# A two-layer gated network with paged attention on one core: the first layers and the attention in one block, router logits packed, first loads cut into four pairs

## The chip, the cores and the metric

The kernel runs on one core of one Trainium2 chip. The time is the device time of one execution in microseconds (us). The engines are PE (TensorE: matrix products, which it writes to PSUM only), DVE (VectorE), ACT (ScalarE), POOL (GpSimd) and SP (SyncE, which here only issues DMAs). SBUF is the on-chip working memory, PSUM the eight banks that PE writes, DRAM the memory off the core. Each engine runs its own queue in order; engines wait for each other by counting semaphores.

## What is computed

The input x has 8 sequences of 128 tokens with 512 features. Two residual steps follow each other (the reference, cut):

```python
x = x + _L0_ffn_ref(_L0_cond_ref(x, ...), ...)
x = x + _L1_ffn_ref(_L1_cond_ref(x, ...), ...)
# _L0_cond: base = x W^T; logits = x Wr^T + 5 * one_hot(language); top 2, softmax -> gates of 8 experts
#           out = base + 2 * sum_e gate_e * (x A_e^T) B_e^T               (rank 16 per expert)
# _L0_ffn : base = x W^T + b; probs = softmax(x R^T + r) over 15 routes, the 8 best mapped to 8 experts
#           out = base + 2 * sum_e w_e * (x A_e^T) B_e^T
# _L1_cond: q, k, v = x Wq^T, x Wk^T, x Wv^T; rmsnorm and rotary positions on q and k; 512 cached keys
#           from pages plus 128 new ones, masked by length; softmax(q k^T) v; times Wo^T
# _L1_ffn : gate network with layer norm, top 2 of 8 experts with a capacity, base + gated low-rank part
```

## The kernel before

Features lie on the 128 partitions, tokens along the free axis, in two halves of 512 tokens. Every matrix operand is split into a high part (rounded by ACT's copy) and a low part (the difference, by DVE or POOL), and `mm3` (from L285) makes three products of a pair: high x high (L287), high x low (L288), low x high (L289), each with 512 moving columns unless told otherwise.

The program has three blocks with a barrier between them.

**The first block** (`first_block`, from L461) does the two layers of step L0. SP loads the first layer's weights in one DMA of 1,280 KB (`load_w`, L495), then its expert matrix, the router weights, x in two halves (L502) and small inputs. When the first layer's weights are split (semaphore `split_w`), it loads the second layer's weights into the same buffer, and then the first eight chunks of the attention weights (`att_w`, 2,560 KB) into the tile `prob`. A layer on PE (`layer_tensor`, L350 on) is: `hidden(0)` (12 products), `logits(0)` and `logits(1)` (12 each), `hidden(1)` (12), `turn_logits` (8 transposes); then `base(0, o)` for four output blocks o (12 products each, with `turn_gates(0)` ahead of the last), `experts(0, o)` (3 products each), and the same for half 1, in which `base(1, o)` and `experts(1, o)` alternate. On the way DVE turns the logits into gates (`top2_gates`, L425 on, or the softmax from L639), widens them (`widen_gates`, L457), and PE transposes them (L341). `layer_gated_vector` multiplies the hidden values by the gates (L395), ACT copies the high part (L410), DVE subtracts for the low part `b_hg_lo` (L397), and only then may `experts` run. The second layer's weights are split by ACT (L572, L573) and POOL (L543, L545).

Beside this the block makes two tables in DRAM: masks, by POOL (L222; mask b waits until mask b-2 is stored), and rotary sines and cosines. For these DVE works out and folds angles (`Tables.angles`, L185 to L202), ACT takes the sines (L212, L213), and DVE multiplies (`Tables.tables`, L228 to L237). The result x1 of the second layer is split and stored to DRAM (`x1_split`).

**The second block** (`attention`, from L685) starts after the barrier. ACT and DVE split the eight chunks of the first weight group (L881, L966), then 64 steps (8 key heads x 8 sequences) follow in a software pipeline: each step computes scores of step i, projects q, k and v of step i+1, and sums values and the output product of step i-1. The body is written out by hand for each engine (`body(i, prev, cur, nxt)`); `Step(-1)` is the prologue that only projects for step 0, `Step(0)` has no predecessor, and from `Step(1)` on the loop runs. In a step POOL gathers key pages by indirect DMA (L802), splits the next weight chunk (L809), and takes part in rotation and normalisation.

**The third block** (`last_layer`, from L1224) does the last gated layer. Its vector chain for the gate network runs through L1309 to L1322, then PE transposes (L1356). POOL adds the two parts of x1 (L1265) as soon as their 16 loads have landed.

```python
def mm3(pe, out, lhs, rhs, start, stop):
    pe.matmul(out, lhs[0], rhs[0], start=start, stop=False)
    pe.matmul(out, lhs[0], rhs[1], start=False, stop=False)
    return pe.matmul(out, lhs[1], rhs[0], start=False, stop=stop)
```

Of the kernel before, what the change touches and what calls it, by code (L numbers as in the profile page):

```python
# [31 lines left out]
P = 128  # L32
# [85 lines left out]
class Ahead:  # L118


    def __init__(self, sb):
        self.xs = [sb(f"xs{p}", [P, 2 * DM], F32R) for p in range(2)]
        self.page_row = sb("page_row", [P, SEQS * KT], I32)
        self.page_in, self.row_of = sb("page_in", [P, SEQS * KT], I32), sb("row_of", [P, SEQS * KT], I32)
        self.head_no = sb("head_no", [P, KVH * KT], I32)


def build(nc, t):
    top = ExitStack()
    with top:  # L130
# [10 lines left out]
        first_block(nc, t, ps, cst, ones, prob, ahead, x1_split, rope_tab, mask_tab)  # L141
        att = top.enter_context(nc.sbuf_tensor("att", [P, SEQS, DM], F32))
# [3 lines left out]
        attention(nc, t, ps, cst, prob, ahead, w_hi, w_lo, x1_split, rope_tab, mask_tab, att)  # L146
# [3 lines left out]
class Tables:  # L150
# [28 lines left out]

    def angles(self, dve, link):  # L180

        shape = [P, SEQS, 64]
        ang, cosr, turns = self.sin, self.cos, self.turns
# [9 lines left out]
        for part in (TWO_PI_1, TWO_PI_2, TWO_PI_3):  # L193
            link(dve.scalar_tensor_tensor(out=ang[:, :, :], in0=turns[:, :, :], scalar=-part, in1=ang[:, :, :],
                                          op0=ALU.mult, op1=ALU.add))
        below_pi = float(np.float32(3.1415925))
# [44 lines left out]
class Layer:  # L241


    def __init__(self, sb, name, routes, placed=None):
# [3 lines left out]
        self.route_hi, self.route_lo = (sb(name + n, [P, CT, routes], F32R) for n in ("_route_hi", "_route_lo"))  # L248
# [9 lines left out]
class Work:  # L258


    def __init__(self, sb, sem, name):
        self.hid = sb(name + "_hid", [P, 2, HALF])
        self.gate = sb(name + "_gate", [P, SEQS, EXP])
        self.gate_wide = sb(name + "_gate_wide", [P, SEQS, P])
        self.hg = sb(name + "_hg", [P, 2, HALF])
        self.hg_hi, self.hg_lo = sb(name + "_hg_hi", [P, 2, HALF], F32R), sb(name + "_hg_lo", [P, 2, HALF], F32R)
# [29 lines left out]
class LayerTensor:  # L296
# [6 lines left out]
    def hidden(self, h):  # L303

        L, a = self.L, slice(DM, DM + P)
        for c in range(CT):
            ins = mm3(self.pe, self.ps[:, 4 + h, :], (L.w_hi[:, c, a], L.w_lo[:, c, a]),
                      (self.x_hi[h][:, c, :], self.x_lo[h][:, c, :]), c == 0, c == CT - 1)
        ins.then_inc(self.wk.hid_done, 1)

    def logits(self, h):
# [3 lines left out]
        for c in range(CT):  # L315
            ins = mm3(self.pe, self.ps[0:L.routes, 7 - h, :], (L.route_hi[:, c, :], L.route_lo[:, c, :]),
                      (self.x_hi[h][:, c, :], self.x_lo[h][:, c, :]), c == 0, c == CT - 1)
        ins.then_inc(self.wk.logits_wide, 1)

    def turn_logits(self):  # L320

        n = self.L.routes
# [30 lines left out]
def layer_tensor(pe, k, ps, ident, x_hi, x_lo, L, wk, ident_in=None):  # L353

    part = LayerTensor(pe, k, ps, ident, x_hi, x_lo, L, wk)
    pe.wait_ge(wk.inputs_ready, 2 * k + 1)
    pe.wait_ge(wk.split_w, 2 * k + 2)
    if k:
        pe.wait_ge(wk.hid_copied, 2 * k)
    part.hidden(0)  # L360
# [13 lines left out]
    for o in range(CT):  # L374
        if o == CT - 1:
            part.turn_gates(0)
        base(0, o)
    for o in range(CT):
        part.experts(0, o, o)
    for o in range(CT):  # L380
# [5 lines left out]
    part.experts(1, CT - 1, CT - 1)  # L386

# [25 lines left out]
def layer_logits_scalar(act, k, ps, L, wk):  # L413
# [3 lines left out]
    for h in range(2):  # L417
        act.wait_ge(wk.logits_wide, 2 * k + h + 1)
        act.activation(wk.hg[0:L.routes, h, :], ps[0:L.routes, 7 - h, :], ACT.Copy).then_inc(wk.logits_copied, 1)
# [41 lines left out]
def first_block(nc, t, ps, cst, ones, prob, ahead, x1_split, rope_tab, mask_tab):  # L461
    ident, iota = cst[:, C_ID:C_ID + P], cst[:, C_IOTA:C_IOTA + EXP]
    with ExitStack() as ctx:
        sb = lambda n, s, d=F32: ctx.enter_context(nc.sbuf_tensor(n, s, d))
        sem = lambda n: ctx.enter_context(nc.semaphore(n))
        x = sb("x", [P, CT, TOK])


        first, second, other = ([sb(f"split{i}_{n}", [P, CT, HALF], F32R) for n in ("hi", "lo")] for i in range(3))
        x_hi, x_lo = zip(first, second)  # L470
        y_hi, y_lo = zip(first, other)
        raw_w = sb("raw_w", [P, CT, DM + P])
        raw_b = sb("raw_b", [P, DM])
        tab = Tables(sb, sem, cst, rope_tab, mask_tab)
        L = [Layer(sb, "cond0", EXP), Layer(sb, "ffn0", NR1)]
        wk = Work(sb, sem, "b0")
        lang, lang_f = sb("lang", [P, SEQS], I32), sb("lang_f", [P, SEQS])
        base_b, route_b = sb("base_b", [P, CT]), sb("route_b", [P, NR1])
        emap, emap_f = sb("emap", [P, NR1], I32), sb("emap_f", [P, NR1])
        onehot = sb("onehot", [P, EXP, NR1])  # L480
        lg0, bias0 = sb("lg0", [P, SEQS, EXP]), sb("bias0", [P, SEQS, EXP])
        t2 = top2_buffers(sb, "t2")
        lg1, pr1, rest1 = (sb(n, [P, SEQS, NR1]) for n in ("lg1", "pr1", "rest1"))
        st1 = sb("st1", [P, 3, SEQS])
        best1 = sb("best1", [P, SEQS, 8])
        spread = sb("spread", [P, SEQS, EXP, NR1])
        s_x, s_w, s_small = [sem("x_in0"), sem("x_in1")], [sem("w_in0"), sem("w_in1")], sem("small_in")
        x_hi_done, w_hi_done, chain, exp_in, exp_out, stored, group_in, x1_lo_done, route_in, pages_in, page_rows, half_stored, ahead_in = (
            sem(n) for n in ("x_hi_done", "w_hi_done", "chain", "exp_in", "exp_out", "stored", "group_in", "x1_lo_done", "route_in", "pages_in", "page_rows", "half_stored", "ahead_in"))
        block = ctx.enter_context(nc.Block())  # L490

        @block.sync
        def _(sp):
            def load_w(k):
                sp.dma_start(raw_w[:, :, :], t[L[k].name + "_w"]).then_inc(s_w[k], 16)  # L495
                sp.dma_start(raw_b[:, :], t[L[k].name + "_lb"]).then_inc(s_w[k], 16)

            load_w(0)
            for k in range(2):
                sp.dma_start(L[k].route_w[:, :, :], t[L[k].name + "_route"]).then_inc(route_in, 16)  # L500
            for h in range(2):
                sp.dma_start(x[:, :, halves(h)], t["x"][:, :, halves(h)]).then_inc(s_x[h], 16)  # L502
            for dst, src in ((lang[:, :], t["lang"]), (base_b[:, :], t["ffn0_b"]), (route_b[:, :], t["ffn0_route_b"]),
                             (emap[:, :], t["emap"])):
                sp.dma_start(dst, src).then_inc(s_small, 16)
            tab.load(sp, t)
            for dst, src in ((ahead.page_in, "pages"), (ahead.row_of, "row_of"), (ahead.head_no, "head_no")):
                sp.dma_start(dst[:, :], t[src]).then_inc(pages_in, 16)
# [971 lines left out]
```

## Time and profile before

| | |
|---|---|
| median of 3 runs | 1306.6 us (1305.71 to 1310.45) |
| profiled execution, its own time | 1305.91 us |
| its span, first to last instruction | 1303.8 us |
| mean granted TensorE clock | 0.985 of 2.4 GHz |
| busy | PE 1250.1 us (96%), DVE 930.9 (71%), ACT 845.1 (65%), POOL 845.2 (65%) |
| DMA | 149.60 MB, mean 115 GB/s |

2.1 us of the profiled execution's time lie around its span. PE is the busiest engine; the profile's slices show it below 90% in the first, in the third and fourth, and in the last two of the 40 slices (32.6 us each).

### The profile page before, as it was taken

The numbers are of one execution on the slowest core, as the hardware profiler recorded it, in microseconds if no ns is written. First come the engines' busy times: TensorE is split into PE (matmuls) and PEld (weight loads), VectorE is DVE, ScalarE is ACT, GpSimd is POOL, SyncE is SP. The second block draws the span as 40 slices with busy tenths as digits, with TensorE's granted clock in tenths as the row PEclk, the third lists the DMA queues.
The fourth block names the chain that finished last, engine by engine and source line by source line (L and its number), as shares of the span: only waits on it lengthen the run. The fifth ranks groups of instructions, "written<-read, shape, count | busy, mean of one in ns | idle before, by whom it ended". The sixth has DMA issues, their size and how long they took to land. (4 is left out here: it accounts for less than half of the span.)

```text
span 1303.8 us, 27975 instructions
## 1 busy us (share of the span) xinstructions
PE 1250.1 (96%) x7280; PEld 1077.8 (83%) x7280; DVE 930.9 (71%) x2086; ACT 845.1 (65%) x2123; POOL 845.2 (65%) x982
## 2 busy tenths in 40 slices
PE   5994899999999999999999999999999999999969
PEld 3783788888888888888888888888888888888747
DVE  6464677777777777777777777777777777777664
ACT  4223677777777777776777777777777776777510
POOL 3505777777777777777777777777777777777130
PEclk9996899999999999999999999999999999999989
DMA  8245333333333333333333333333333323332051
GB/s 291 75 129 182 107 102 117 117 117 121 121 111 118 109 102 112 117 116 121 116 115 114 102 104 119 115 120 121 119 112 115 105 100 117 116 121 77 1 133 65
DMA packets 77267, 149.60 MB, mean 115 GB/s; under 512 B 10816, under 2 KB 31680, under 8 KB 76992
## 3 DMA queue, kind: packets, MB, share of 16 engines
q1 hardware_dynamic: 64960, 115.80, 26.8%
q0 software_dynamic: 12288, 33.57, 8.1%
q8 instruction: 10, 0.16, 0.0%
q14 instruction: 9, 0.07, 0.0%
HBM read 138.32 MB, written 11.01 MB: 115 GB/s over the span
## 5 line engine op out<-in xcount | busy, mean ns | idle before, releaser
L802 POOL DMA_INDIRECT kv<-in_kv,rows x256 | 260.9, 1019 | 107.3 <-POOL rows L797 52.9
L985 DVE CUSTOM_DVE_ANT_0 prob<-ps,mask,r_q 128x640 f32<-128x640 f32 x256 | 225.2, 880 | 87.1 <-PE ps L289 83.9
L892 ACT ACTIVATE prob<-prob,top 128x640 f32<-128x640 f32 x256 | 210.7, 823 | 103.5 <-DVE top L985 103.3
L888 ACT ACTIVATE pt_hi<-ps 128x512 fp32r<-128x512 f32 x320 | 191.6, 599 | 121.4 <-PE ps L1092 121.4
L974 DVE TENSOR_TENSOR pt_lo<-ps,pt_hi 128x512 fp32r<-128x512 f32 x320 | 220.1, 688 | 65.0 <-ACT pt_hi L888 60.9
L1092 PE MATMUL ps<-cst,prob 128*128 128x128 f32 x1280 | 192.3, 273 | 2.3 <-DVE prob L1001 2.2
L287 PE MATMUL ps<-w_hi,xs 128*128 (+1 forms) x512 | 180.2, 352 | 13.7 <-DVE w_lo L966 12.0
L1092 PEld LDWEIGHTS ps<-cst,prob 128*128 128x128 f32 x1280 | 158.0, 141 | 37.9 <-DVE prob L1001 1.6
L287 PE MATMUL ps<-kt_hi,qt_hi 128*128 128x320 f32 x512 | 179.9, 351 | 1.4 <-DVE kt_lo L1051 1.0
L289 PE MATMUL ps<-w_hi,xs 128*128 (+1 forms) x512 | 175.1, 342 | 0.0
L288 PE MATMUL ps<-w_lo,xs 128*128 (+1 forms) x512 | 174.2, 340 | 0.0
L289 PE MATMUL ps<-kt_hi,qt_lo 128*128 128x320 f32 x512 | 158.6, 310 | 0.0
L288 PE MATMUL ps<-kt_lo,qt_hi 128*128 128x320 f32 x512 | 157.8, 308 | 0.0
L1128 PE MATMUL ps<-pt_lo,v_hi 128*128 128x512 f32 x320 | 127.7, 399 | 0.6 <-DVE pt_lo L974 0.6
L1126 PE MATMUL ps<-pt_hi,v_lo 128*128 128x512 f32 x320 | 126.0, 394 | 0.0
L1125 PE MATMUL ps<-pt_hi,v_hi 128*128 128x512 f32 x320 | 126.0, 394 | 0.0
L287 PEld LDWEIGHTS ps<-w_hi,xs 128*128 128x128 f32 x512 | 97.5, 190 | 28.0 <-DVE w_lo L966 12.4
L1001 DVE TENSOR_SCALAR prob<-prob,inv 128x640 f32<-128x640 f32 x192 | 115.0, 599 | 6.8
L289 PEld LDWEIGHTS ps<-w_hi,xs 128*128 128x128 f32 x512 | 97.4, 190 | 11.7
L1135 PE MATMUL ps<-w_hi,ot_hi 128*128 (+1 forms) x256 | 106.2, 415 | 0.8 <-ACT ot_hi L942 0.8
L288 PEld LDWEIGHTS ps<-w_lo,xs 128*128 128x128 f32 x512 | 97.9, 191 | 8.6
L842 POOL TENSOR_TENSOR v_lo<-kv,v_hi 128x640 fp32r<-128x640 f32 x64 | 100.7, 1573 | 4.2 <-ACT v_hi L919 4.2
(239 smaller groups left out, 2830.3 us busy)
## 6 DMA issues: line engine op xcount, KB each, us to landing
xs<-x_split SPq DMA_DIRECT2D x64, 512.0 KB, 3.2
mask<-mask_tab SPq DMA_DIRECT2D x64, 320.0 KB, 3.9
w_raw<-in_att_w SPq DMA_DIRECT2D x63, 320.0 KB, 2.8
rope<-rope_tab SPq DMA_DIRECT2D x64, 256.0 KB, 3.6
kv<-in_kv,rows POOLq DMA_INDIRECT x256, 3.0
prob<-in_att_w SPq DMA_DIRECT2D x1, 2560.0 KB, 12.5
mask_tab<-mask_part SPq DMA_DIRECT2D x8, 320.0 KB, 2.3
x<-in_x SPq DMA_DIRECT2D x2, 1024.0 KB, 8.2
```

The source lines that it names most:

```text
L287: pe.matmul(out, lhs[0], rhs[0], start=start, stop=False)
L288: pe.matmul(out, lhs[0], rhs[1], start=False, stop=False)
L289: return pe.matmul(out, lhs[1], rhs[0], start=False, stop=stop)
L802: pool.indirect_dma_start(kv[p][:, j, :], None, t["kv"], bass.IndirectOffsetOnAxis(ap=rows[p][:, j:j + 1], axis=0)).then_inc(kv_in[p], 16)
L888: act.activation(out, ps[:, bank, 0:width], ACT.Copy).then_inc(hi_done, 1)
L892: act.activation(prob[:, i.parity, h, :], prob[:, i.parity, h, :], ACT.Exp, bias=top[:, h:h + 1], scale=-1.0, accum_out=den[:, h:h + 1]).t ...
L974: dve.tensor_tensor(out, ps[:, bank, 0:width], hi_part.bitcast(F32), ALU.subtract).then_inc(lo_done, 1)
L985: dve.tensor_tensor_reduce(prob[:, p, h, :].rearrange("p (a k) -> p a k", a=2), ps[:, BANK_S + 2 * (h % 2):BANK_S + 2 * (h % 2) + 2, 0:KEY ...
L1092: ins = pe.transpose(ps[:, bank, n * P:n * P + P], block_ap, ident)
L1125: pe.matmul(out, v_hi[v][:, j, :], p_hi, start=(j == 0), stop=False)
L1126: pe.matmul(out, v_lo[v][:, j, :], p_hi, start=False, stop=False)
L1128: pe.matmul(out, v_hi[v][:, j, :], p_lo, start=False, stop=(j == KT)).then_inc(pv_done, 1)
```

## The change

1. One block holds the first layers and the attention. The code of the first layers becomes a class `FirstLayers`, whose methods `sync`, `gpsimd`, `scalar`, `vector`, `tensor` run at the head of the attention block's engine programs. Its layer weights and split x lie in the attention's weight tiles.
2. The second half of the second layer is spread over the prologue: before the first projection PE runs `base(1, 0)`, the gate transposes and `base(1, 1)`; the four `finish_tensor` parts stand between the steps of the prologue; DVE and ACT have matching parts. The projections of steps 0 and 1 read x1 from SBUF, not from DRAM.
3. The low parts of the first eight weight chunks are made by POOL; ACT makes the high parts five and three at a time inside the layers. The clearing of `att` on POOL moves from the prologue to the end of step 0.
4. `logits` puts high and low router weights side by side as one stationary operand: 8 products in place of 12 per half, twice the rows, which `layer_logits_joined` adds on DVE. The last layer uses it too.
5. The first layer's weights and the first half of x come in four pairs of pieces, each split as it lands; `hidden(0)` of the first layer waits piece by piece. PE first runs 12 products of a tile of ones.
6. In the first layer the folding of the angles (`fold_angles`) and the sines stand behind the gates, not ahead of the logits.

```diff
-        first_block(nc, t, ps, cst, ones, prob, ahead, x1_split, rope_tab, mask_tab)
...
+            first = FirstLayers(nc, t, sem, ps, cst, ones, prob, ahead, (w_hi, w_lo), w_hi_done, x1_split, rope_tab, mask_tab)
...
     def logits(self, h):
...
-            ins = mm3(self.pe, self.ps[0:L.routes, 7 - h, :], (L.route_hi[:, c, :], L.route_lo[:, c, :]),
-                      (self.x_hi[h][:, c, :], self.x_lo[h][:, c, :]), c == 0, c == CT - 1)
+            for part in (self.x_hi, self.x_lo):
+                ins = self.pe.matmul(self.ps[0:2 * L.routes, 7 - h, :], L.route_both[:, c, :], part[h][:, c, :],
+                                     start=(c == 0 and part is self.x_hi), stop=(c == CT - 1 and part is self.x_lo))
...
+def layer_logits_joined(dve, out, ps, routes):
+
+    both = ps[:, 7, 0:2 * SEQS * routes].rearrange("p (b s e) -> p b e s", b=SEQS, s=2)
+    return dve.tensor_reduce(out, both, AX.X, ALU.add)
...
+    def sync(self, sp):
...
+        for c in range(CT):
+            sp.dma_start(self.raw_w[:, c, :], t["cond0_w"][:, c, :]).then_inc(self.s_w0[c], 16)
+            sp.dma_start(self.x[:, c, halves(0)], t["x"][:, c, halves(0)]).then_inc(self.s_x0[c], 16)
...
+        sp.dma_start(self.x[:, :, halves(1)], t["x"][:, :, halves(1)]).then_inc(self.s_x1, 16)
+        sp.dma_start(self.raw_b[:, :], t["cond0_lb"]).then_inc(self.s_b0, 16)
...
+        sp.wait_ge(self.wk.split_w, 2)
+        sp.dma_start(self.raw_w[:, :, :], t["ffn0_w"]).then_inc(self.s_w1, 16)
...
+    def scalar(self, act):
...
+        layer_hidden_scalar(act, 0, ps, wk)
+        self.tab.sines(act)
+        act.wait_ge(self.s_w1, 32)
+        act.activation(L[1].w_hi, self.raw_w[:, :, :], ACT.Copy).then_inc(self.lw_hi_done, 1)
+        act.activation(L[1].b_hi, self.raw_b[:, :], ACT.Copy).then_inc(self.lw_hi_done, 1)
+        for h in range(2):
+            layer_gated_scalar(act, 0, h, wk)
...
+        act.wait_ge(self.group_in, 16)
+        group_hi(range(0, 5))
...
+    def vector(self, dve):
...
+        widen_gates(dve, wk)
+        self.tab.fold_angles(dve, link)
+        for h in range(2):
+            layer_gated_vector(dve, 0, h, ps, wk)
...
+    def tensor(self, pe):
+        wk = self.wk
+        pe.wait_ge(self.chain, 1)
+        for b in range(12):
+            pe.matmul(self.ps[:, 0, 0:P], self.ones[:, :], self.ones[:, :], start=True, stop=True)
...
+        self.last.base(1, 0, LAST_BANK[0])
+        self.last.turn_gates(1)
+        pe.wait_ge(wk.bank_free, 8 + LAST_BANK[1] + 1)
+        self.last.base(1, 1, LAST_BANK[1])
+        pe.wait_ge(self.x1_lo_done, CT)
+
+    def finish_tensor(self, pe, part):
+
+        if part == 0:
+            pe.wait_ge(self.wk.bank_free, 8 + LAST_BANK[2] + 1)
+            self.last.base(1, 2, LAST_BANK[2])
+        elif part == 1:
+            for o in range(3):
+                self.last.experts(1, o, LAST_BANK[o])
+        elif part == 2:
+            pe.wait_ge(self.wk.gated, 4)
+            self.last.base(1, 3, LAST_BANK[3])
+        else:
+            self.last.experts(1, 3, LAST_BANK[3])
...
             gather(Step(0), range(KT))
...
+            for w in range(SEQS):
+                at = slice(w * CHUNK, (w + 1) * CHUNK)
+                pool.wait_ge(w_hi_done, w + 1)
+                pool.tensor_tensor(w_lo[:, at], first.group[:, w, :], w_hi[:, at].bitcast(F32), ALU.subtract).then_inc(w_lo_done, 1)
...
             dve.wait_ge(wk.logits_done, 1)
...
-            link(dve.tensor_tensor(hid[:, :, :], ps[:, 7, 0:SEQS * GH].rearrange("p (b e) -> p b e", b=SEQS), row(0), ALU.add))
+            link(layer_logits_joined(dve, hid[:, :, :], ps, GH))
+            link(dve.tensor_tensor(hid[:, :, :], hid[:, :, :], row(0), ALU.add))
```

Three places show how the instructions move. First ACT in the first layer, from the router's logits to the gated values (`b_hg` holds the logits, then the gated hidden values; `raw_w` is the second layer's weight as loaded). Before:

```order
L212 ACTIVATE sin<-sin 128x512
L213 ACTIVATE cos<-cos 128x512
L419 ACTIVATE b_hg<-ps 8x512 x2
L566 ACT_TABLE_LOAD
L566 ACTIVATE t_small<-t_small 128x8
L405 ACTIVATE b_hid<-ps 128x512 x2
L572 ACTIVATE ffn_w_hi<-raw_w 128x2560
L573 ACTIVATE ffn_b_hi<-raw_b 128x512
L410 ACTIVATE b_hg_hi<-b_hg 128x512
```

With the change:

```order
L446 ACTIVATE b_hg<-ps 16x512 x2
L604 ACTIVATE t_small<-t_small 128x8
L432 ACTIVATE b_hid<-ps 128x512 x2
L229 ACT_TABLE_LOAD
L229 ACTIVATE sin<-sin 128x512
L230 ACTIVATE cos<-cos 128x512
L608 ACTIVATE w_hi<-raw_w 128x2560
L609 ACTIVATE w_hi<-raw_b 128x512
L437 ACTIVATE b_hg_hi<-b_hg 128x512
```

The two sines went from ahead of the logits to behind the hidden values, and the second layer's weights and the high part of the gated values now stand behind them.

Second POOL, from the second layer's weights to the first rotation of the attention (`kv` are the gathered pages, `q_b` the rotated queries). Before:

```order
L543 TENSOR_TENSOR ffn_w_lo<-raw_w,ffn_w_hi 128x2560
L545 TENSOR_TENSOR ffn_b_lo<-raw_b,ffn_b_hi 128x512
L463 UNCONDITIONAL_BRANCH
L788 UNCONDITIONAL_BRANCH
L790 MEMSET minus_half 128x4
L797 TENSOR_TENSOR rows<-page_row,head_no 128x4
L802 DMA kv<-in_kv,rows 128x256 x4
L816 MEMSET att 128x4096
L829 TENSOR_TENSOR q_b<-q_raw,rope 128x512
```

With the change:

```order
L577 TENSOR_TENSOR w_lo<-raw_w,w_hi 128x2560
L579 TENSOR_TENSOR w_lo<-raw_b,w_hi 128x512
L898 MEMSET minus_half 128x4
L905 TENSOR_TENSOR rows<-page_row,head_no 128x4
L910 DMA kv<-in_kv,rows 128x256 x4
L923 TENSOR_TENSOR w_lo<-prob,w_hi 128x640 x8
L937 TENSOR_TENSOR q_b<-q_raw,rope 128x512
```

The barrier's branches and the clearing of `att` are gone from here, and eight subtractions of 640 columns came in.

Third PE in the attention's prologue, from the end of the projection of k and v to the first scores (`split_other` is a half of the second layer's input). Before:

```order
L289 MATMUL ps<-w_hi,xs 128x256
L1092 MATMUL ps<-cst,q_a 128x128 x4
L1195 MATMUL ps<-cst,kv 128x128 x4
L1210 MATMUL ps<-cst,k_a 128x128
L287 MATMUL ps<-kt_hi,qt_hi 128x320
```

With the change (the first rows, and then the rows around the last transpose):

```order
L305 MATMUL ps<-b_hg_hi,w_hi 128x512
L306 MATMUL ps<-b_hg_lo,w_hi 128x512
L307 MATMUL ps<-b_hg_hi,w_lo 128x512
L1213 MATMUL ps<-cst,q_a 128x128 x4
L1322 MATMUL ps<-cst,kv 128x128 x4
L305 MATMUL ps<-split_other_hi,w_hi 128x512
```

```order
L307 MATMUL ps<-split_other_hi,w_lo 128x512
L1339 MATMUL ps<-cst,k_a 128x128
L305 MATMUL ps<-b_hg_hi,w_hi 128x512
L306 MATMUL ps<-b_hg_lo,w_hi 128x512
L307 MATMUL ps<-b_hg_hi,w_lo 128x512
L305 MATMUL ps<-kt_hi,qt_hi 128x320
```

Products of the second layer's second half now stand between the transposes of the prologue.

## Rows read from the trace of the kernel before

**Rows 1.** Busy by stage: stretch, length, busy us (instructions) of each engine, clock, DMA, GB/s

```profile
13.98:57.36 43.38, 43.38 (x184) 32.28 (x185) 23.62 (x70) 14.88 (x22) 27.51 (x15) 1.00 0.43 158
57.36:98.28 40.92, 40.91 (x185) 30.40 (x183) 24.94 (x63) 8.22 (x15) 0.00 (x0) 1.00 0.43 126
...
110.25:142.58 32.33, 22.10 (x98) 17.94 (x99) 15.93 (x33) 15.08 (x45) 26.05 (x31) 0.76 0.41 139
142.58:1236.00 1093.42, 1089.68 (x6550) 955.53 (x6549) 820.81 (x1827) 785.65 (x2005) 778.42 (x928) 1.00 0.33 110
```

The engines stand in the order PE products, PE weight loads, DVE, ACT, POOL; the clock is a share of 2.4 GHz.

**Rows 2.** Timeline, PE's first product of the attention: start, us, engine, line, [idle before <-releaser]

```profile
110.25 0.80 PE L287 MATMUL ps<-w_hi,xs 128*128 128x512 f32 x1 [11.98 <-DVE w_lo L966]
```

**Rows 3.** Timeline of the start: ACT on the second half of x, PE's products

```profile
12.72 2.18 ACT L555 ACTIVATE split_hi<-x 128x512 fp32r<-128x512 f32 x4
...
13.98 0.77 PE L287 MATMUL ps<-split_hi,cond_w_hi 128*128 128x512 f32 x1 [13.98 <-DVE cond_b_lo L606]
...
19.67 0.44 PE L288 MATMUL ps<-split_lo,cond_route_hi 128*8 128x512 f32 x1
...
27.59 0.40 PE L289 MATMUL ps<-split_hi,cond_w_lo 128*128 128x512 f32 x1
```

**Rows 4.** Timeline of the first layer: angles, gates, sines, second layer's weights, products

```profile
22.30 0.43 DVE L197 TENSOR_SCALAR sin<-sin 128x512 f32<-128x512 f32 x1
...
33.92 0.69 DVE L457 COPY b_gate_wide<-b_gate 128x1024 f32<-128x1024 f32 x1
...
24.87 0.63 ACT L212 ACTIVATE sin<-sin 128x512 f32<-128x512 f32 x1 [8.67 <-DVE cos L202]
...
32.35 2.35 ACT L572 ACTIVATE ffn_w_hi<-raw_w 128x2560 fp32r<-128x2560 f32 x1
34.58 0.64 ACT L573 ACTIVATE ffn_b_hi<-raw_b 128x512 fp32r<-128x512 f32 x1
...
37.00 0.60 PE L341 MATMUL ps<-cst,b_gate_wide 128*128 128x128 f32 x4
...
40.23 0.40 PE L287 MATMUL ps<-b_hg_hi,cond_b_hi 128*128 128x512 f32 x1
```

**Rows 5.** Timeline: second layer's weights loaded and split; DVE and PE in half 1

```profile
13.86 0.33 SPq L495 DMA_DIRECT2D raw_w<-in_ffn_w  x1
...
42.35 5.73 POOL L543 TENSOR_TENSOR ffn_w_lo<-raw_w,ffn_w_hi 128x2560 fp32r<-128x2560 f32 x1
48.03 1.75 POOL L545 TENSOR_TENSOR ffn_b_lo<-raw_b,ffn_b_hi 128x512 fp32r<-128x512 f32 x1
...
47.86 0.77 DVE L397 TENSOR_TENSOR b_hg_lo<-b_hg,b_hg_hi 128x512 fp32r<-128x512 f32 x1 [0.70 <-ACT b_hg_hi L410]
...
48.99 0.39 PE L287 MATMUL ps<-b_hg_hi,cond_b_hi 128*128 128x512 f32 x1
```

**Rows 6.** Timeline of the second layer's gates; then two lines' durations, ns min/median/max

```profile
76.41 0.69 DVE L457 COPY b_gate_wide<-b_gate 128x1024 f32<-128x1024 f32 x1
...
77.72 0.60 PE L341 MATMUL ps<-cst,b_gate_wide 128*128 128x128 f32 x4
...
L809 POOL TENSOR_TENSOR w_lo<-w_raw,w_hi x63: 1560/1579/1592, 129.8 to 1201.0; 128x640 f32 x60, 128x640 fp32r<-128x640 f32 x3
...
L1001 DVE TENSOR_SCALAR prob<-prob,inv x192: 552/555/1731, 127.5 to 1224.9; 128x640 f32<-128x640 f32 x192
```

**Rows 7.** Timeline of the last layer; last a group of the page: busy, mean ns, idle before

```profile
1258.39 0.42 DVE L1320 TENSOR_TENSOR ghid<-ghid,small 128x256 f32<-128x256 f32 x1
1258.85 8.93 DVE L1321 TENSOR_TENSOR ghid<-ghid,small 128x256 f32<-128x256 f32 x1
...
1283.26 0.17 DVE L1332 TENSOR_SCALAR allowed<-ps 128x16 f32<-128x16 f32 x1 [3.02 <-PE ps L1369]
...
1258.69 8.80 POOL L1265 TENSOR_TENSOR x<-x,prob 128x4096 f32<-128x4096 f32 x1 [0.80 <-DMA prob<-x_split]
...
L974 DVE TENSOR_TENSOR pt_lo<-ps,pt_hi 128x512 fp32r<-128x512 f32 x320 | 220.1, 688 | 65.0 <-ACT pt_hi L888 60.9
```

More of the change, by code:

```diff
@@ L682, with attention @@
 SPARE = slice(KEYS // 2, KEYS // 2 + P)
-def attention(nc, t, ps, cst, prob, ahead, w_hi, w_lo, x1_split, rope_tab, mask_tab, att):
+def attention(nc, t, ps, cst, prob, ahead, w_hi, w_lo, w_hi_done, w_lo_done, x1_split, rope_tab, mask_tab, att, first):
     ident = cst[:, C_ID:C_ID + P]
@@ L771, in body @@
                 if not nxt:
+                    return
+                if not prev and not cur:
+                    sp.wait_ge(first.wk.gated_lo, 4)
+                    sp.wait_ge(w_lo_done, 7)
+                    load_w(Step(8))
+                    load_mask(Step(0))
+                    sp.wait_ge(first.half_stored, 16 * 2 * CT)
                     return
@@ L868, in body @@
                     gather(m, range(KT - 2, KT) if cur else range(KT))
+                if cur and not prev:
+                    pool.wait_ge(first.x1_lo_done, 2 * CT)
+                    pool.memset(att[:, :, :], 0.0).then_inc(cleared, 1)
             run(pool, body)
@@ L957, in body @@
                     act.activation(kt_hi[:, CACHE:KEYS], ps[:, BANK_KN, SPARE], ACT.Copy).then_inc(kn_hi_done, 1)
+                if not cur and nxt:
+                    first.finish_scalar(act)
             run(act, body)
@@ L1017, in body @@
                                       cosine, ALU.mult).then_inc(q_cos, 1)
+                if not cur and nxt:
+                    first.finish_vector(dve, 0)
                 if prev:
@@ L1057, in body @@
                                       ALU.subtract).then_inc(kn_lo_done, 1)
+                if not cur and nxt:
+                    first.finish_vector(dve, 1)
                 if prev:
@@ L1076, in project @@
             def project(n, base, at, width, out, done):
+                held_back = isinstance(n.trip, int) and n.off < 2
                 for c in range(CT):
[L1078 removed]
+                    if held_back:
+                        x = [part[0][:, c, n.off * P:n.off * P + P] for part in (first.x1_hi, first.x1_lo)]
+                    else:
+                        x = xs[n.parity][:, c * P:c * P + P], xs[n.parity][:, DM + c * P:DM + c * P + P]
                     w = [part[:, ds(base + (at + c * width), width)] for part in (w_hi, w_lo)]
@@ L1196, in body @@
                     ins.then_inc(kc_turned, 1)
+                    if not cur:
+                        first.finish_tensor(pe, 2)
                 if prev:
```

540 lines of the change are left out of this document (287 added, 253 removed).

## The prediction

> **What bounds the kernel now.** I read the busy times by stage first. In the loop of the attention PE is busy for 1089.68 of 1093.42 us at the full granted clock, and the change takes nothing out of a step there [rows 1]. What can be won lies around the loop. In the two first layers PE is busy throughout [rows 1], from 13.98 us on [rows 3], so what counts there is how many products PE runs, at which clock, and whether a new wait opens. Then PE idles 11.98 us until the attention's first product at 110.25 [rows 2], and in the 32.33 us of the prologue and step 0 it is busy for only 22.10 at a granted clock of 0.76, a mix of its two levels; POOL is the busiest engine of that stretch, with 26.05 us without the issue of its gathers [rows 1]. The timeline of the last layer shows one more hole: a DVE instruction of 256 columns takes 8.93 us, while its twin ahead of it took 0.42 [rows 7].
>
> Two prices of PE serve below. From 13.98 to 19.67 stand 13 products, 0.438 us each (the low level, 1.2 GHz); from 19.67 to 27.59 there are 34, 0.233 each (the high one, 2.4 GHz) [rows 3]. The gap is 0.205 per product.
>
> **The start.** The twelve products of ones and the four pairs bring `hidden(0)` forward, but the logits still wait for the second half of x. ACT began to split that at 12.72, in 2.18 us for four copies [rows 3]; the 256 KB expert matrix now comes behind it, for which I take 0.7 off. So 12.0 + 2.2 + one subtraction of 0.7 [rows 7] gives 14.9. After it come 16 logits products in place of 24, and 12 of `hidden(1)`. Between the end of `hidden(0)`, some 11 us, and 14.9 PE idles, so I let the first 13 run at the low level: 5.7 + 15 x 0.233 = 9.2, the end at 24.1. Before, it was 27.59 + 0.3. So 3.8 us are won here; 6.6 if the clock is up all the while, 0.7 if it stays down.
>
> **First layer, a new wait.** Folding and sines now stand behind the gates. Gates were done at 34.61 and PE wanted them at 37.00, and the gated values at 40.23 [rows 4]. All this moves 3.8 earlier, the gates 0.3 less for the added sum: gates at 31.1, PE ready for the gated values at 36.4. But ACT's copy of the gated values now queues behind the fold (22.30 to 24.87, 2.57 us), two sines (some 1.15), the weights (34.58 - 32.35 = 2.23) and 0.64 for the expert matrix [rows 4]: 31.1 + 6.6 = 37.7, then 0.70 and 0.69 for high and low part [rows 5] make 39.1. PE waits 2.7.
>
> In half 1 the low part `b_hg_lo` came 7.6 after 40.23 [rows 4, 5], hence now at 46.7. POOL's subtraction of the second layer's weights took 42.35 to 48.08 [rows 5]. Its start hangs on masks that wait in the DMA queue behind loads issued at 13.86 [rows 5]; these now go at 15.5, behind the split of x's second half, so the subtraction runs from 44.0 to 49.7. The rows show that DVE does not read two SBUF tiles beside such an instruction: the 256 columns took 8.93 beside POOL's 8.80 [rows 7], and at 47.86 DVE's 0.77 stretched POOL's next one to 1.75 [rows 5]. So `b_hg_lo` ends at 50.4, and PE takes up the product that stood at 48.99 [rows 5] 1.4 later. The layer ends **1.4 us later** than before; what the start won is gone. (Not held, it would be 1.1 earlier.)
>
> **Second layer.** Eight products fewer, 1.9. Before, the gates were ready at 77.10 and PE at 77.72 [rows 6]; by the sums so far PE is ready at 77.2. New beside this chain are eight POOL subtractions of 1.58 each [rows 6], which DVE used to make behind the barrier, 12.6 together. Five fall on the rotary tables ahead of the gates, three on the gates. Most instructions there read two SBUF tiles and follow one another with a gap in which POOL can slip in. The cost is between 0 and 12.6. The normalising instruction of the loop, exposed to POOL in the same way, has a median of 0.555 and a maximum of 1.731 [rows 6], so holds are rare there; but in the loop POOL has no run of splits. I take half, 6.2: gates at 83.1, a wait of 5.9. The Trainium skill (SBUF — State Buffer, Who interferes with whom) says that a VectorE instruction with two SBUF inputs and a GpSimd one that reads SBUF block each other for the whole instruction, whichever issues first winning. By that rule taken at each of the eight the time would be 6.4 above mine, 1288; by the median row it would be 8.4 below, 1273.
>
> After 5.9 us of idling I let one run of 12 be at the low level. From 83.1: gate transposes 0.35, `base(0, 3)` 5.25, experts 2.8, `base(1, 0)` 2.8, transposes 0.35, `base(1, 1)` 2.8: the projection starts at 97.5.
>
> **The boundary.** It started at 110.25 [rows 2], so 12.7 are won: the barrier, the way of x1 through DRAM, and the split of eight chunks are gone, and 36 products (8.4) of the second layer moved behind the projection. There they lie beside a chain of ACT, POOL and DVE that took 12.95 from projection to scores, with PE busy for 8.45 at the mixed clock; at the high level the projections take 4.2 and the fillers 8.4, so that the chain hardly grows. Of the 32.33 us to step 1 [rows 1] I change nothing, since POOL's chain through step 0 sets them. The clearing of `att` now follows it and delays POOL's next chunk; PE does not wait for that soon. SP's stores of x1 lie beside step 0.
>
> **The last layer.** The logits lose 8 products (1.85), of which 0.2 goes to the wait for the second half's split, and the added sum of 512 PSUM columns costs 0.72 (0.69 [rows 7] and a gap). So the chain is 0.9 earlier: the instruction of 8.93 would start at 1257.95, take 0.42, and its successor would start at 1258.4. POOL's add waits for its last load and starts at 1258.69 [rows 7], 0.3 behind. Then DVE is not held: 9.4 us, and some 2.2 as PE, without the idling, runs 8 transposes and 6 products at the high level. **11.6 us** up to 1283.26 [rows 7]; 0 if POOL comes first.
>
> **Sum.** 1305.91 - 12.7 - 11.6 = 1281.6, against the profiled execution's own time. The median of the runs is 0.7 above it; I leave that out: **1281.5 us**. A measurement of this kernel can tell some 0.5%, 6.5 us, from no change.
>
> **Rivals.** (1) POOL's add still wins in the last layer. The margin is 0.3 us, and the landing of 16 loads can move by that. All else as forecast: 1293. (2) Nothing holds DVE in the first layers and the clock is up at the start. Then the start's 6.5 less the wait of 2.7 stay, the logits give 1.9, the second layer has no wait, and the projection starts at 77.72 - 5.7 + 11.9 = 83.9: with the last layer free 1305.9 - 26.3 - 11.6 = 1268. The median of 0.555 speaks for it, the 8.93 against it. (3) The change doesn't do what it says: the late products do not fill holes but queue ahead of the chain, as DVE's three residual sums stand ahead of the rotated key. That is 8.4 back: 1290. (4) Slower: the clock. Each wait inside the layers (pieces of x, 2.7, some 3, 5.9) may drop PE to the low level, after which 13 products cost 0.205 more each. I count two such drops. If PE stayed low through the layers, 154 products beyond those would cost 31.5 and put it above 1313; that is nearly half of the products of both layers, and the granted clock of 1.00 in these stretches [rows 1] speaks against it.
>
> **Chances.** Forecast 0.47 (its own range 1274 to 1287, from the holds of 0 to 12.6 and the clock at the start), rival 1 0.33, rival 2 0.12, rival 3 0.05, rival 4 0.03. The range from 1271 to 1297 holds the first two with their bounds and the third, and leaves out 2 in 10. Faster by over 0.5%: 0.94; within: 0.03 (rivals 1 and 3 together); slower: 0.03.
>
> **What would show it.** In the changed profile: PE's first logits at about 14.9, with product spacing of 0.44 or 0.23; a wait of PE of 2 to 3 us for the gated values of the first layer, released by ACT or DVE; `b_hg_lo` of half 1 lengthened beside POOL's 2560 columns; table and gate instructions of the second layer lengthened towards 1.6 us; the first projection near 97.5; the successor of the two additions in the last layer ahead of POOL's add, with no DVE instruction of 8 us. I am wrong if the first projection starts before 88 or after 104, if the loop's step grows, or if the last layer keeps its long instruction.

## The result and the profile after

| | before | changed |
|---|---|---|
| median | 1306.15 us (4 runs, 1305.18 to 1310.45) | 1286.7 us (4 runs, 1285.68 to 1288.24) |
| ratio | | 0.9852, 95% interval 0.9839 to 0.9865 |
| profiled execution, its span | 1305.91, 1303.8 us | 1288.24, 1286.2 us |
| mean granted clock | 0.985 | 0.987 |
| busy: PE, DVE, ACT, POOL | 1250.1, 930.9, 845.1, 845.2 us | 1247.3, 933.6, 844.8, 858.4 us |

The change is worth 19.45 us, or 17.7 between the two profiled executions; the forecast was 24.6 and 24.4. The stated range, 1271 to 1297, held it; the forecast's own, 1274 to 1287, held it by 0.3 us. To see where the difference lies, cut both spans at four products of PE. The changed kernel's, from the timeline (start, us, engine, line, operation; idle time before it and what ended it):

```profile
16.37 0.61 PE L337 MATMUL ps<-w_hi,cond_route_both 128*16 128x512 f32 x1 [3.60 <-DVE w_lo L659]
...
25.47 0.67 PE L346 MATMUL ps<-cst,b_hg 16*128 16x16 f32 x8
...
40.03 0.47 PE L305 MATMUL ps<-b_hg_hi,w_hi 128*128 128x512 f32 x1 [2.32 <-DVE b_hg_lo L424]
...
52.91 0.80 PE L305 MATMUL ps<-b_hg_hi,w_hi 128*128 128x512 f32 x1 [3.99 <-DVE b_hg_lo L424]
...
62.67 0.39 PE L305 MATMUL ps<-w_hi 128*128 128x512 f32 x1
...
87.96 1.12 PE L362 MATMUL ps<-cst,b_gate_wide 128*128 128x128 f32 x4 [7.01 <-DVE b_gate_wide L490]
...
102.51 0.39 PE L305 MATMUL ps<-w_hi 128*128 128x512 f32 x1
...
115.89 0.31 PE L305 MATMUL ps<-kt_hi,qt_hi 128*128 128x320 f32 x1
...
135.71 0.61 PE L305 MATMUL ps<-kt_hi,qt_hi 128*128 128x320 f32 x1
...
1231.74 4.49 PE L1482 MATMUL ps<-cst,att 128*128 128x128 f32 x32 [1.06 <-PEq L783]
```

The last row is the start of the last layer. In the kernel before it is this one:

```profile
1239.72 4.49 PE L1350 MATMUL ps<-cst,att 128*128 128x128 f32 x32 [1.05 <-PEq L687]
```

| stage | before | changed | difference | forecast |
|---|---|---|---|---|
| up to the attention's first projection | 110.25 [rows 2] | 102.51 | -7.74 | -12.7 |
| from there to step 1 | 32.33 [rows 1] | 33.20 | +0.87 | 0 |
| from step 1 to the last layer | 1239.72 - 142.58 = 1097.14 | 1231.74 - 135.71 = 1096.03 | -1.11 | 0 |
| the last layer, to the end of the span | 1303.8 - 1239.72 = 64.08 | 1286.2 - 1231.74 = 54.46 | -9.62 | -11.6 |

So the miss is 5.0 us in the first layers and 2.0 in the last one. The busy times of the first three stages and the loop (columns as in [rows 1]):

```profile
16.37:62.67 46.30, 39.99 (x164) 29.21 (x165) 26.05 (x67) 12.77 (x19) 29.01 (x20) 0.90 0.43 159
62.67:102.51 39.84, 32.83 (x142) 25.19 (x140) 30.40 (x60) 13.26 (x22) 14.24 (x8) 0.87 0.33 99
102.51:135.71 33.20, 25.60 (x135) 21.95 (x134) 17.40 (x37) 16.04 (x47) 21.49 (x27) 0.88 0.59 185
135.71:1229.16 1093.45, 1089.31 (x6555) 956.10 (x6553) 824.41 (x1827) 785.06 (x2005) 782.10 (x929) 1.00 0.34 110
```

Before, PE was busy throughout both layers, and the clock column shows 1.00 [rows 1]; yet the first 13 products stood 0.438 us apart [rows 3], the spacing of the low level, so the column misses that stretch. Now PE idles for 6.3 and 7.0 us in the two layers, and the clock is 0.90 and 0.87: the waits of 3.60, 3.99 and 7.01 are followed by products at the low level, the one of 2.32 is not. The loop's row ends at another product than the one in [rows 1], so the two can't be set side by side; cut at the same products, in the table's third line, the loop is 1.1 us of 1097 shorter, and no run tried why. What held PE shows on DVE and POOL, and on SP's queue, which issues the second layer's weights (first row):

```profile
16.95 0.33 SPq L561 DMA_DIRECT2D raw_w<-in_ffn_w  x1
...
46.68 5.63 POOL L577 TENSOR_TENSOR w_lo<-raw_w,w_hi 128x2560 fp32r<-128x2560 f32 x1
...
47.67 5.18 DVE L424 TENSOR_TENSOR b_hg_lo<-b_hg,b_hg_hi 128x512 fp32r<-128x512 f32 x1 [0.70 <-ACT b_hg_hi L437]
...
64.19 8.76 POOL L923 TENSOR_TENSOR w_lo<-prob,w_hi 128x640 fp32r<-128x640 f32 x5 [3.91 <-ACT w_hi L586]
...
64.35 1.70 DVE L245 TENSOR_SCALAR turns<-sin 128x512 f32<-128x512 f32 x1 [0.15 <-DVE split_other_lo L686]
...
67.60 3.94 DVE L254 TENSOR_TENSOR table_part<-cos,normw 128x512 f32<-128x512 f32 x2
...
74.52 1.29 DVE L254 TENSOR_TENSOR table_part<-cos,normw 128x512 f32<-128x512 f32 x2 [0.42 <-DMA rope_tab<-table_part]
...
81.65 5.48 POOL L923 TENSOR_TENSOR w_lo<-prob,w_hi 128x640 fp32r<-128x640 f32 x3 [8.70 <-ACT w_hi L586]
...
83.36 2.37 DVE L710 TENSOR_TENSOR spread<-pr,onehot 128x960 f32<-128x960 f32 x1
...
87.21 0.69 DVE L490 COPY b_gate_wide<-b_gate 128x1024 f32<-128x1024 f32 x1
...
1250.10 0.42 DVE L1453 TENSOR_TENSOR ghid<-ghid,small 128x256 f32<-128x256 f32 x1
...
1251.19 8.95 POOL L1396 TENSOR_TENSOR x<-x,prob 128x4096 f32<-128x4096 f32 x1 [2.05 <-DMA prob<-x_split]
...
1258.78 1.42 DVE L468 CAST t_where_f<-t_where 128x64 f32<-128x64 uint32 x1
...
1265.62 0.17 DVE L1464 TENSOR_SCALAR allowed<-ps 128x16 f32<-128x16 f32 x1 [3.45 <-PE ps L1501]
```

`b_hg_lo` of half 1, 0.69 us elsewhere, takes 5.18 and ends at 52.85, half a us after POOL's 2560 columns (52.31). Tables and gates are stretched beside the eight splits. In the last layer DVE's additions come before POOL's sum this time, and the 8.93 us of [rows 7] are gone; only the small cast at its end is caught. That costs nothing, for DVE then waits 3.45 us for PE all the same (last row).

### The profile page after: what moved, and what is told of

Same layout as the page of the kernel before. It is cut to its first block and busy times, and to the rows that moved or that the text cites. A ratio compares the mean times of both kernels' runs of the same rounds, so it can differ in the third digit from the quotient of the medians.

```text
span 1286.2 us, 27981 instructions
## 1 busy us (share of the span) xinstructions
PE 1247.3 (97%) x7280; PEld 1079.0 (84%) x7280; DVE 933.6 (73%) x2081; ACT 844.8 (66%) x2123; POOL 858.4 (67%) x990
## 5 line engine op out<-in xcount | busy, mean ns | idle before, releaser
L305 PE MATMUL ps<-w_hi,xs 128*128 (+1 forms) x496 | 171.7, 346 | 0.2
L307 PE MATMUL ps<-w_hi,xs 128*128 (+1 forms) x496 | 167.7, 338 | 0.0
L306 PE MATMUL ps<-w_lo,xs 128*128 (+1 forms) x496 | 167.5, 338 | 0.0
L937 POOL TENSOR_TENSOR q_b<-q_raw,rope 128x512 f32<-128x512 f32 x64 | 86.1, 1346 | 39.8 <-ACT q_raw L1023 36.0
L305 PEld LDWEIGHTS ps<-w_hi,xs 128*128 128x128 f32 x496 | 93.3, 188 | 13.3 <-issue 1.0
L307 PEld LDWEIGHTS ps<-w_hi,xs 128*128 128x128 f32 x496 | 93.3, 188 | 10.8
## 6 DMA issues: line engine op xcount, KB each, us to landing
prob<-in_att_w SPq DMA_DIRECT2D x1, 2560.0 KB, 12.7
```

## The experiments

My theory: three stretches are set by which of DVE and POOL starts first, at `b_hg_lo`, at the second layer's tables and gates, and at the last layer's additions. Rivals: the chains are long by their own order, the start or the packed logits pay directly, the late products only queue.

**1. The last layer's wait alone, in the kernel before.**

```diff
+            pool.wait_ge(hid_ready, 1)
             pool.wait_ge(s_x1, 16 * 2 * SEQS)
```

> The kernel before, in which POOL's sum of x1 in the last layer waits until DVE's gate chain has reached its last instruction before PE's transposes. Theory: the instruction of 8.93 us takes 0.42, and the last layer ends 9 to 11 us earlier: 1295 to 1297.5, so that this wait alone gives about half of what the whole change gives. Rival (the sum then holds DVE or the additions of x1 at the end as long): 1303 or more.

Measured: 1296.75 us against 1306.18, ratio 0.9922 (0.9906 to 0.9939). One wait on POOL gives 9.4 us, about half of what the whole change gives. The two rows have changed places:

```profile
1259.80 0.42 DVE L1322 TENSOR_TENSOR ghid<-ghid,small 128x256 f32<-128x256 f32 x1
...
1260.63 8.93 POOL L1266 TENSOR_TENSOR x<-x,prob 128x4096 f32<-128x4096 f32 x1 [1.78 <-DVE ghid L1323]
```

**2. The race lost again, in the changed kernel.** Eight products more, as many as packing took out:

```diff
             part.logits(0)
+            for _ in range(8):
+                pe.matmul(ps[:, 5, :], z_hi[:, 0, 0:P], z_hi[:, 0, 0:HALF], start=True, stop=True)
             pe.wait_ge(blk_lo, SEQS)
```

> The changed kernel with eight products more (into a bank that is overwritten afterwards) between the two halves of the last layer's logits, the number that packing took out. Theory (a race with POOL's sum of x1 decides the last layer): DVE's chain comes 1.7 later, POOL's sum of 4096 columns starts ahead of one of the instructions L1451 to L1453, which then takes 6 to 9 us, and the time is 1294 to 1299. Rival (packing counts only as products of PE): 1288.5.

Measured: 1298.05, ratio 0.9934 (0.9913 to 0.9955): 11.4 us above the changed kernel for products that cost 1.9.

```profile
1250.62 8.80 POOL L1396 TENSOR_TENSOR x<-x,prob 128x4096 f32<-128x4096 f32 x1 [0.36 <-DMA prob<-x_split]
...
1250.76 8.95 DVE L1452 TENSOR_TENSOR ghid<-ghid,small 128x256 f32<-128x256 f32 x1
```

POOL starts 0.14 us ahead, and DVE is held to its end. In this layer packing pays above all because it wins the race.

**3. The hold in the first layer.**

```diff
+        pool.wait_ge(self.wk.gated_lo, 2)
         pool.wait_ge(self.lw_hi_done, CT + 2)
```

> The changed kernel, in which POOL's subtraction of 2560 columns (second layer's weights) waits until DVE has made both low parts of the first layer's gated values. Theory (the shared port): b_hg_lo of half 1 falls from 5.18 to 0.69 us, PE's wait of 3.99 at 48.9 us and the eight products at the low level after it go, some 5.5 us in the first layer; the second layer's gates still meet POOL's eight splits, so between 3 and 5.5 us come through to the time: 1281 to 1284. Rival (the subtraction of DVE is slow for another reason, such as the loads that run then): PE's wait stays at 4 us and the time at 1286.7.

Measured: 1282.33, ratio 0.9814 (0.9798 to 0.9831), as the theory had it. Its timeline:

```profile
48.06 0.69 DVE L424 TENSOR_TENSOR b_hg_lo<-b_hg,b_hg_hi 128x512 fp32r<-128x512 f32 x1 [0.70 <-ACT b_hg_hi L437]
...
48.83 5.72 POOL L578 TENSOR_TENSOR w_lo<-raw_w,w_hi 128x2560 fp32r<-128x2560 f32 x1 [2.38 <-DVE b_hg_lo L424]
...
50.66 0.69 DVE L687 TENSOR_TENSOR split_other_lo<-ps,split_other_hi 128x512 fp32r<-128x512 f32 x1 [1.91 <-ACT split_other_hi L615]
...
62.49 7.67 POOL L924 TENSOR_TENSOR w_lo<-prob,w_hi 128x640 fp32r<-128x640 f32 x5
...
64.86 5.85 DVE L254 TENSOR_TENSOR table_part<-cos,normw 128x512 f32<-128x512 f32 x1 [2.62 <-DMA rope_tab<-table_part]
```

The third row lies wholly beside POOL's 5.72 and still takes 0.69: one of its operands is in PSUM. The last row is a single table product, whose operands are both in SBUF; it was held not by one split but through the rest of the run of five, which ends at 70.16, and itself ends at 70.71.

**4. The eight splits behind the gates.**

```diff
+            pool.wait_ge(first.wk.gates_wide, 2)
             for w in range(SEQS):
```

> The changed kernel, in which POOL's eight subtractions of 640 columns wait until the second layer's gates are widened. Theory (the port holds DVE's tables and gates): the table instructions fall back to 0.43 to 0.69 us, the gates come at some 81 in place of 87.9, PE's wait of 7.01 falls below 1 and the twelve products at the low level after it go; the splits then fall beside DVE's gated values, sums and low parts of x1, which gives back some 2 to 4 us: 1280 to 1283. Rival (DVE's chain is long by its own order, tables ahead of the gates): PE still waits 5 us or more and the time stays within 2 us of 1286.7.

Measured: 1279.77, just under the range expected, ratio 0.9789 (0.9773 to 0.9805); 6.9 us better than the changed kernel. PE's wait of 7.01 is gone. Tables and gates run at their own length, and the splits now lengthen `b_hg_lo` and the low parts of x1, which cost PE 0.3 us ahead of the experts and 0.5 ahead of the projection:

```profile
65.38 0.43 DVE L245 TENSOR_SCALAR turns<-sin 128x512 f32<-128x512 f32 x1 [0.15 <-DVE split_other_lo L686]
...
78.56 1.16 DVE L710 TENSOR_TENSOR spread<-pr,onehot 128x960 f32<-128x960 f32 x1
...
81.17 0.69 DVE L490 COPY b_gate_wide<-b_gate 128x1024 f32<-128x1024 f32 x1
...
84.06 1.54 DVE L424 TENSOR_TENSOR b_hg_lo<-b_hg,b_hg_hi 128x512 fp32r<-128x512 f32 x1 [0.70 <-ACT b_hg_hi L437]
```

**5. Both waits together.**

> The changed kernel with both waits on POOL: the 2560 columns wait for the first layer's last low part, the eight splits for the second layer's gates. Theory (two holds at two places, each on PE's path): what the one run gave, 4.4, and the other, 6.9, add up, less what the second layer can no longer use because DVE's tables wait for their stores: 1274 to 1278. Rival (both took the same slack): 1279 to 1280, no better than the second alone.

Measured: 1274.15, ratio 0.9761 (0.9745 to 0.9778). 4.4 and 6.9 add up to 11.3; 12.5 were found. By the profiled executions it is 5.8 and 8.2, together 14.0, and 14.5. So the two gains add up, to about a us: the two holds are separate.

**6. The start alone: logits of half 0 ahead of the wait for half 1 of x.**

```diff
-    pe.wait_ge(wk.inputs_ready, 2 * k + 2)
     part.logits(0)
+    pe.wait_ge(wk.inputs_ready, 2 * k + 2)
     part.logits(1)
```

> The changed kernel in which PE runs the logits of the first half ahead of the wait for the second half of x. Theory (start and hold are tied): eight products fill the wait of 3.6, PE is not at the low level for all of the next twelve, the logits are turned some 3 to 4 us earlier, at 22; then b_hg_lo of half 1 is made at 43 to 44, ahead of POOL's subtraction at 46.7, and is not held, so that PE's wait of 3.99 and the low level after it go as well: 1278 to 1281. Rival (the start is covered): POOL's subtraction still meets it and the time stays at 1286 to 1287.

Measured: 1286.19, ratio 0.985 (0.9833 to 0.9866): nothing, and my theory missed its outcome. The logits were turned at 21.51, 4 us earlier, as expected. But DVE's angles ran until 23.8 all the same, so the gates came only 2.4 earlier, PE's wait for the gated values grew to 3.50, the seven products behind it ran at the low level (0.43 apart), and `b_hg_lo` of half 1 started at 46.46, not at 43 to 44:

```profile
45.99 5.61 POOL L577 TENSOR_TENSOR w_lo<-raw_w,w_hi 128x2560 fp32r<-128x2560 f32 x1
...
46.46 5.68 DVE L424 TENSOR_TENSOR b_hg_lo<-b_hg,b_hg_hi 128x512 fp32r<-128x512 f32 x1 [0.70 <-ACT b_hg_hi L437]
```

Half a us late, it was held as before. What a part of the start wins is lost here to the end of POOL's subtraction, which doesn't hang on PE.

**7. ACT's order in the first layer.** The gated values of half 0 go ahead of the sines, and the second layer's weights behind the copies of half 0's outputs:

```diff
-        self.tab.sines(act)
...
         for h in range(2):
             layer_gated_scalar(act, 0, h, wk)
+            if not h:
+                self.tab.sines(act)
```

> The changed kernel in which ACT copies the gated values of half 0 ahead of the sines, and splits the second layer's weights behind the four copies of half 0's outputs. Theory: PE's wait of 2.32 at 37.7 goes, and b_hg_lo of half 1 ends at 45.7, a us ahead of POOL's subtraction, so the hold goes too: 1279 to 1282. Rival (ACT's order is not what PE waited for, or the later weights hold up something else): 1286 to 1288.

Measured: 1277.91, a us under the range expected, ratio 0.9786 (0.977 to 0.9803). PE's wait of 2.32 is gone, and the same low part is ahead of the same subtraction:

```profile
43.91 0.71 DVE L424 TENSOR_TENSOR b_hg_lo<-b_hg,b_hg_hi 128x512 fp32r<-128x512 f32 x1 [0.70 <-ACT b_hg_hi L437]
...
46.09 5.71 POOL L577 TENSOR_TENSOR w_lo<-raw_w,w_hi 128x2560 fp32r<-128x2560 f32 x1
```

The order of ACT's queue, which showed as a wait of 2.3 us, is worth 8.8: the wait itself, the hold's 3.99, and some 1.5 for the products at the low level behind it make 7.8, and where the last us comes from is not shown. The wait decided who came first 6 us later. At the second layer's gates PE still waits, 7.75.

**8. No products of ones; and 9, no pairs either.** In the second, `hidden(0)` waits for all four pairs at once.

```diff
-        for b in range(12):
-            pe.matmul(self.ps[:, 0, 0:P], self.ones[:, :], self.ones[:, :], start=True, stop=True)
...
-                self.pe.wait_ge(chunk_in, c + 1)
+                self.pe.wait_ge(chunk_in, CT)
```

> The changed kernel without the twelve products of ones at PE's start. Theory (the wait of 3.6 for the second half of x drops the clock whatever PE did before): hidden(0) of the first layer is at the low level but still done before 16.4, logits start at 16.3 to 16.5 as before, the turn stays at 25 to 25.6 and the time within 1 of 1286.7. Rival (the products of ones keep the clock up and with it the start): the turn 2 to 3 later.

> The changed kernel without the products of ones, and with hidden(0) waiting for all four pairs of pieces. Theory: hidden(0) runs from 11.8 at the low level up to 16.9, just when the second half of x is there, so PE has no wait of 3.6, the low level is used up on it, and the logits run at the high one: the turn comes at 24 or before, earlier than with products of ones and pairs, so these two parts win nothing here; the time stays at 1285 to 1287 because POOL's subtraction is met again. Rival (the pairs and the ones are what wins at the start): the turn at 27 to 28, the time 1 to 3 above 1286.7.

Measured: 1283.47, ratio 0.9851 (0.9797 to 0.9905), and 1284.98, ratio 0.9837 (0.978 to 0.9895). The executions of the second spread from 1279.24 to 1293.62, and of the first, three lie between 1283.19 and 1283.67 and one at 1295.08, as much above them as a lost race in the last layer costs (experiment 2); it was not profiled, so its cause is open. Of the totals only this is taken: neither can be told from the changed kernel. The turn of the logits, at 25.47 with ones and pairs, came at 24.73 and, without both, at 23.25:

```profile
11.67 0.77 PE L305 MATMUL ps<-w_hi 128*128 128x512 f32 x1 [11.67 <-DVE w_lo L651]
...
16.73 0.39 PE L337 MATMUL ps<-w_hi,cond_route_both 128*16 128x512 f32 x1
...
23.25 0.66 PE L346 MATMUL ps<-cst,b_hg 16*128 16x16 f32 x8
```

PE starts at 11.67, is at the low level while it waits for nothing, and reaches the logits at the high level just as x is there. With ones and pairs it is done at 12.8, idles for 3.60, and pays the low level on the logits. Without the ones alone, the logits started at 16.59; the first two ran at the high level and the next eight at the low one, so the wait ahead of them, 2.92, cost the clock here too, though a little less than expected. The expected time of this run was missed by 2 to 3 us: POOL's masks, and with them its subtraction, were 2 us earlier (44.62), so that less of `b_hg_lo` was held (1.90 us) and PE waited 0.70 for it. Why the masks were earlier in both runs without ones was not tried.

**10. The second half of the second layer ahead of the projection.** The four `finish_tensor` parts run at once at the end of `tensor`.

> The changed kernel in which PE runs the whole second half of the second layer ahead of the attention's first projection, not between the parts of the prologue. Theory (the 36 products fill holes of the prologue): the first projection starts 8.4 later, the prologue gets 2 to 3 shorter without them, and the time is 1291 to 1295. Rival (they only queue): no more than 1 from 1286.7.

Measured: 1293.2, ratio 0.9893 (0.9863 to 0.9924), 6.5 above the changed kernel. From the projection to the first scores it is 11.0 us here, and 13.4 with the products in between:

```profile
108.55 0.39 PE L305 MATMUL ps<-w_hi 128*128 128x512 f32 x1
...
119.55 0.61 PE L305 MATMUL ps<-kt_hi,qt_hi 128*128 128x320 f32 x1 [0.96 <-DVE kt_lo L1169]
```

So of 8.4 us of products 2.4 lengthen the prologue and 6 are hidden.

**11. All mended.** The edits of 4, 6 and 7, and the second layer's weights subtracted by DVE:

```diff
-        pool.tensor_tensor(L[1].w_lo, self.raw_w[:, :, :], L[1].w_hi.bitcast(F32), ALU.subtract).then_inc(self.wk.split_w, 1)
...
             layer_gated_vector(dve, 0, h, ps, wk)
+            if h:
+                dve.wait_ge(self.lw_hi_done, CT + 3)
+                dve.tensor_tensor(L[1].w_lo, self.raw_w[:, :, :], L[1].w_hi.bitcast(F32), ALU.subtract).then_inc(wk.split_w, 1)
```

> The changed kernel with the logits of the first half early, ACT's order as in the run before, the second layer's weights subtracted by DVE behind its last gated values in place of POOL, and POOL's eight splits behind the second layer's gates. Theory: no wait of PE over 1 us between 18 us and the projection of q, which starts at 84 to 88 in place of 102.5: 1266 to 1272. Rival (another wait takes the place, DVE's added 3.5 us or the stores of the tables): 1274 or more.

Measured: 1266.79, ratio 0.9705 (0.9688 to 0.9721): 20 us better than the changed kernel, which doubles what the change wins over the kernel before. No wait of PE between 18 us and the projection is over 0.6, and the projection comes at 82.51, earlier than expected. The first two stages and the prologue:

```profile
16.08:50.27 34.19, 33.64 (x155) 26.43 (x156) 24.09 (x69) 11.50 (x18) 21.14 (x15) 1.00 0.54 200
50.27:82.51 32.24, 31.08 (x143) 23.24 (x141) 25.14 (x59) 13.04 (x21) 16.57 (x12) 1.00 0.46 137
82.51:115.70 33.19, 24.27 (x133) 20.69 (x134) 18.51 (x39) 16.41 (x48) 22.70 (x28) 0.96 0.60 187
```

PE is busy again, at the high level.

**12. The same with the last layer's order fixed** by the wait of experiment 1 (the run called e8 here is experiment 11):

> The mended kernel of the run labelled e8, in which POOL's sum of x1 in the last layer also waits for DVE's gate chain. In e8 the sum started 0.56 after DVE's last instruction with two SBUF operands, so the race is won by that much. Theory: nothing of the time changes where the race was won, 1265.5 to 1268, and no execution is 8 or more above the others; the wait costs nothing. Rival (the later sum meets DVE's selection of the two best more often): 1 to 3 more, 1268 to 1270.

Measured: 1268.04 against 1307.5, ratio 0.9695 (0.9676 to 0.9715), five executions from 1267.4 to 1268.45. No execution stands out. The time lies on the border between theory and rival, with a kernel before that was 1.8 slower than beside experiment 11; by the ratios the wait can't be told from none (0.9705 without it).

## Why the forecast was right, and where it was short

The sign, the mechanisms and the places held; the gains of two stages, the first layers and the last layer, were put too large.

- **The start.** Logits at 16.37, forecast 14.9; turn at 25.47, forecast 24.1. I had let the copies of the second half of x start at 12.0; x landed for 13.16. The 13 products at the low level were there, from 16.37 to 21.90.
- **The first layer's new wait.** 2.7 forecast, 2.32 found, by the cause named: experiment 7 takes ACT's queue away, and the wait with it.
- **The hold on `b_hg_lo`: the step that failed by size.** It ended at 52.85, forecast 50.4. I had moved POOL's subtraction by 1.6, from the issue of the loads (13.86 to 15.5). The load was issued at 16.95, 3.1 later than before, and the masks that stand ahead of the subtraction let it start at 46.68, 4.3 later, not at 44.0. The wait this makes, 3.99, dropped PE to the low level for its next products, 0.43 apart in place of 0.23, some 1.5 us that stood in no term. Together 3.9 of the 5.0 missed before the projection: PE took up the second layer at 62.67 where my sum gives 58.8.
- **The second layer's gates.** Forecast wait 5.9, found 7.01, the remaining 1.1. Half of 12.6, 6.2, was a choice between two bounds, and that it nearly fits is luck: from the first table instruction to the widened gates DVE took 23.55 us (64.35 to 87.90), and 16.48 with the splits away (65.38 to 81.86 in experiment 4), 7.1 less. Beside the rule that the forecast weighed (the Trainium skill: SBUF — State Buffer, Who interferes with whom), the trace agrees on who is held: two inputs in SBUF, 3.94 in place of 1.29 for two table products, and not one in SBUF and one in PSUM, 0.69 beside POOL's 5.72. The same section of the Trainium skill says that `tensor_scalar` can contend with GpSimd too, under conditions on its operands. Here `turns` took 1.70 beside a split and 0.43 without. The 1288 that the forecast gives for a full hold at each of the eight splits lies near the measured time by chance: not all of 12.6 came, and of the 5.0 us missed ahead of the projection only 1.1 arose at these gates.
- **The boundary.** PE's work from the second layer's gates to the projection went as forecast: 87.96 to 102.51, 14.55 us, forecast 14.4. In the kernel before it is 32.53 (77.72 to 110.25), so 18.0 us are won here and 10.2 of them lost again ahead of the gates. How much of the 18.0 is the barrier, the way through DRAM and the splits, each by itself, no run tried; nor was the packing in the first layers tried alone. Rival 3, that the late products queue, falls by experiment 10, though 2.4 of 8.4 do cost; that was counted at nothing, and shows as part of the +0.87 from the projection to step 1.
- **The last layer.** The forecast's 0.3 us margin went DVE's way (0.63 in the profile, where POOL's sum also came 0.5 later against the start of the layer), and experiments 1 and 2 show both outcomes of the race, worth 9.4 and 11.4. Of 11.6 only 9.62 came. The chain was 0.77 earlier where 0.9 was forecast, the hold gave its 8.5, and PE's transposes and products behind it 2.0 of the forecast 2.2; but eight products from 1257.54 on ran at the low level, 0.2 us dearer each, 1.6 together. I had taken all of PE there at the high level.
- **Rival 1** (POOL wins) did not happen in the profiled execution. **Rival 2**, no hold and the clock up, is nearly what experiment 11 makes, though by other means and with the start improved besides: forecast 1268, measured 1266.8. **Rival 4** fell: each drop of the clock ended after 7 to 13 products. The forecast counted two drops; the profile shows three up to the projection and another in the last layer. The 1.00 of [rows 1] that I set against this rival was a weak argument, as it misses the 13 products of [rows 3].

Between the profiled executions 17.7 us were won, and 19.45 between the medians. Part of such spread can be the hold itself: in experiment 10, whose program is the same up to that point, the same `b_hg_lo` took 3.93 instead of 5.18. For the medians that was not tried.

## What to carry to other kernels

Where POOL has a long instruction on SBUF, look up which DVE instruction with two SBUF operands can fall beside it, and fix the order by a wait that costs nothing, or move the work to the engine that is idle there (experiment 11 does, with other edits): what is won or lost ahead of such a place can turn into 4 to 11 us behind it. A gain at the start is worth something only if the waits behind it hang on the same chain. And before warming a clock, see whether a wait follows that cools it again.

## What the runs showed that I had not expected

A run of POOL instructions without a gap can hold one DVE instruction for several of them: in experiment 3 a table product of 0.69 us took 5.85, to the end of five splits, and in experiment 7 the same product took 7.15, while in the changed kernel the two engines took turns (3.94 for two, beside splits of 1.75). So the price of a hold is not always that of one POOL instruction. When it is the one or the other, no run shows.

A wait of 3.6 us, of 4.0 and of 7.0 was each followed by 7 to 13 products at the low level, and the one of 2.3 and those of 0.5 to 1.3 between the pieces at the start by none in the profiled execution of the changed kernel. Other runs differ: in experiment 6 the pieces ran at the low level from 10.49 on, after waits of 1.53 and 0.68, and in experiment 10 a wait of 2.73 was followed by none. Without ones and with no wait inside, 11 products ran at the low level from a cold start and the rest at the high one.
